# Newton steps of the softmax normalizers on GpSimd, for pairs of units, in a fused attention and mixture-of-experts layer

**Profiler page.** One profiled execution on the slowest core, in us unless ns is written; L12 is line 12 of the kernel. 1 busy time (PEld: TensorE's weight loads), 2 busy tenths in 40 slices (PEclk: granted clock), 3 DMA queues, 4 the chain that ended last, 5 costly groups with the idle time before them and its releaser, 6 DMA issues.

```text
span 1418.1 us, 38040 instructions
## 1 busy us (share of the span) xinstructions
PE 1212.4 (85%) x15776; PEld 820.0 (58%) x15776; DVE 1294.7 (91%) x782; ACT 701.9 (49%) x1342; POOL 998.5 (70%) x808
## 2 busy tenths in 40 slices
PE   4997988888888888888888889888888889888886
PEld 3455655556555655555555556555565556555554
DVE  4545999999999999999998999999999999999997
ACT  2524555555545555555554555455555555555552
POOL 3406777787777777777776677777777777777773
PEclk9898999999999999999998999999999999999998
DMA  2310000000011100000011100000011000000000
GB/s 69 80 68 16 26 32 27 28 24 31 31 41 42 40 32 23 31 24 31 27 44 43 35 29 24 31 27 28 27 37 57 33 32 24 31 29 26 31 17 16
DMA packets 32979, 47.75 MB, mean 34 GB/s; under 512 B 14368, under 2 KB 18592, under 8 KB 32928
## 3 DMA queue, kind: packets, MB, share of 16 engines
q1 hardware_dynamic: 32352, 45.95, 9.5%
q10 hardware_dynamic: 576, 1.06, 0.3%
HBM read 26.03 MB, written 4.19 MB: 21 GB/s over the span
## 4 chain that ended last, share of the span: by engine, by line
DVE 49%; PE 37%; issue 11%; ACT 1%; DMA 1%; DVEq 0%; SPq 0%; ACTq 0%
DVE mx L625 40%; PE scores L805 14%; PE context_bank L831 8%; PE scores L775 8%; DVE normalizers L634 3%; DVE normalizers L631 3%; DVE ex L643 2%; PE scores L757 2%; PE scores L750 1%; PE normalizers L842 1%; DMA x_sb<-x 1%; PE context_bank L739 1%; PE normalizers L739 1%; PE scores L693 0%; PE scores L755 0%
## 5 line engine op out<-in xcount | busy, mean ns | idle before, releaser
L625 DVE TENSOR_REDUCE mx<-scores 128x128 bf16<-128x2048 f32 x256 | 586.2, 2290 | 34.1 <-PE scores L775 22.6
L643 DVE TENSOR_TENSOR ex<-ex,normalizers 128x2048 f32<-128x2048 f32 x256 | 583.4, 2280 | 3.8 <-ACT ln_z L460 1.6
L394 POOL TENSOR_TENSOR hid<-ex 128x512 f32<-128x512 f32 x256 | 326.7, 1276 | 338.8 <-ACT ex L481 314.7
L842 PE MATMUL normalizers<-hid,ident 128*128 128x128 f32 x2048 | 297.8, 289 | 81.8 <-DVE ex L643 81.8
L805 PE MATMUL scores<-mx,neg_ident 128*128 128x512 bf16 x1024 | 273.3, 391 | 94.6 <-DVE mx L625 91.2
L402 POOL TENSOR_TENSOR hid<-hid 128x512 f32<-128x512 f32 x256 | 324.8, 1269 | 20.1
L831 PE MATMUL context_bank<-ex,v_st 128*32 128x128 f32 x8192 | 332.9, 282 | 3.1 <-DVE ex L643 3.1
L842 PEld LDWEIGHTS normalizers<-hid,ident 128*128 128x128 f32 x2048 | 250.3, 193 | 134.5 <-issue 89.6
L397 POOL TENSOR_TENSOR hid<-ex 128x512 f32<-128x512 f32 x256 | 324.2, 1266 | 0.0
L775 PE MATMUL scores<-q_st,k_st 72*128 72x128 bf16 x4096 | 320.3, 221 | 1.5 <-ACT ex L484 0.5
L460 ACT ACTIVATE ln_z<-normalizers 128x128 f32<-128x128 f32 x256 | 71.1, 278 | 453.8 <-PE normalizers L842 453.8
(11 more groups left out here) (110 smaller groups left out, 272.5 us busy)
## 6 DMA issues: line engine op xcount, KB each, us to landing
k_st<-k_parts SPq DMA_DIRECT2D x64, 288.0 KB
v_st<-v_pad SPq DMA_DIRECT2D x64, 256.0 KB, 2.4
q_st<-q_parts SPq DMA_DIRECT2D x48, 96.0 KB
k_parts<-ex SPq DMA_DIRECT2D x12, 128.0 KB, 2.2
q_parts<-ex SPq DMA_DIRECT2D x12, 128.0 KB, 2.2
x_sb<-x SPq DMA_DIRECT2D x4, 256.0 KB, 6.3
out<-hid SPq DMA_DIRECT2D x4, 256.0 KB, 2.6
w_sb<-w ACTq DMA_DIRECT2D x1, 640.0 KB, 7.5
```

The lines of the kernel that those rows point to most:

```text
L394: pool.tensor_tensor(sum2[:, j % 2, 0, :], e[:, 1024:1536], e[:, 1536:2048], ALU.add).then_inc(s_pair, 1)
L625: dve.tensor_reduce(mx[:, par, :], all_heads(par), AX.X, ALU.max).then_inc(s_m, 1)
L643: dve.tensor_tensor(e, e, r, ALU.mult).then_inc(s_p, 1)
L842: ins = pe.matmul(z_of(k), ident[:, :], sum4[:, k % 2, P * h:P * h + P], start=(h == 0), stop=(h == 3))
```

**Starting point.**

| what | value |
| --- | --- |
| time, median of 3 | 1424.45 us (1418.71 to 1426.44) |
| profiled execution: its own time | 1419.94 us |
| its span | 1418.1 us |
| granted clock of TensorE, share of full | 0.979 |
| busy, share of span: TensorE matmuls | 85% |
| VectorE | 91% |
| ScalarE | 49% |
| GpSimd | 70% |
| ScalarE's logarithm of 128 x 128 sums (L460), mean of one | 278 ns |
| ScalarE's exponential of it (L462), mean of one | 309 ns |
| VectorE's Newton steps for four units (L631, L634), mean of one | 699 and 700 ns, 64 of each |

**Reference program.**

```python
def _layernorm(x):                       # eps 1e-5, over the last axis
    return (x - mean(x)) / sqrt(var(x) + eps)

# x: (1, 2048, 128) f32; 16 heads of 8
xn = _layernorm(x)
Q, K, V = proj(Wq, bq), proj(Wk, bk), proj(Wv, bv)          # of xn, (1, 16, 2048, 8)
scores = einsum('bhqd,bhkd->bhqk', Q, K) * (1 / sqrt(8))
attn = softmax(scores, axis=1)                               # over the 16 heads
context = einsum('bhqk,bhkd->bhqd', attn, V)
attention = einsum('bsd,ed->bse', context.transpose(0, 2, 1, 3).reshape(1, 2048, 128), Wo) + bo
# mixture of 8 experts, 2 per token, hidden width 64, and a shared expert of width 128
ffn = sum_e where(token chose e, mlp_e(xn) * mean_weight_e, 0) + mlp_shared(xn)
out = x + attention + ffn
```

**Modification.** The two Newton steps go from VectorE to GpSimd, and work on two units at a time instead of four. ScalarE copies each sum out of PSUM with its sign turned (`z_to_sbuf`), and takes the logarithm from the copy. GpSimd multiplies the negated sums by the rough reciprocals (`newton_product`); ScalarE adds two (`add_two`); GpSimd multiplies by the rough reciprocals again (`newton_reciprocal`); ScalarE copies each refined reciprocal to PSUM (`reciprocal_to_psum`), where VectorE reads it for the multiplication, now of the unit five back. The last five units read it from SBUF. GpSimd's first two additions, of 512 columns each, become one of 1024, which waits for the last of the three exponentials. The context is of the unit seven back, and is added in pieces of one, two and one quarters.

```diff
--- before.py
+++ after.py
@@ -29,6 +29,8 @@
 PAIRS = KT // 2
 EBUF = 8
+LAG = 5
+CTX_LAG = 7
 SCALE = float(1.0 / np.sqrt(DK).astype(np.float32))
@@ -104,7 +107,10 @@
         mx = sb("mx", [P, 2, P], BF16)
         ln_z = sb("ln_z", [P, 2, P])
-        r0 = sb("r0", [P, QS, P])
+        neg_z = sb("neg_z", [P, 2, 2, P])
+        r0 = sb("r0", [P, 2, 2, P])
+        newton = sb("newton", [P, 2 * P])
+        rr = sb("rr", [P, 2, 2, P])
         ex = sb("ex", [P, EBUF, 2048])
@@ -113,7 +119,7 @@
         kf, qf, rest = ex[:, 0, :], ex[:, 1, :], ex[:, 2:4, :]
-        sum2 = hid[:, 0, 0:4, :].rearrange("p (b g) n -> p b g n", b=2)
+        sum2 = hid[:, 0, 0:4, :].rearrange("p (b g) n -> p b (g n)", b=2)
         sum4 = hid[:, 1, 0:2, :]
@@ -177,10 +183,13 @@
         s_quad = sem("quad_sums_ready")
         s_z = sem("z_ready")
+        s_zc = sem("z_copied")
         s_ln = sem("ln_z_ready")
         s_rr = sem("rough_reciprocal_ready")
         s_nw = sem("newton_product_ready")
-        s_r = sem("reciprocal_ready")
+        s_tw = sem("two_added_to_newton_product")
+        s_r = sem("reciprocal_pair_ready")
+        s_rc = sem("reciprocal_copied_to_psum")
         s_p = sem("probs_ready")
@@ -214,7 +223,20 @@
         def z_of(k):
-            return ps_z[:, P * (k % QS):P * (k % QS) + P]
+            return ps_z[:, P * (k % 2):P * (k % 2) + P]
+        def r_of(k):
+            return ps_z[:, P * (2 + k % 2):P * (2 + k % 2) + P]
+        def in_pair(t, k):
+            return t[:, (k // 2) % 2, k % 2, :]
+        def pair_of(t, k):
+            return t[:, (k // 2) % 2].rearrange("p k n -> p (k n)")
         def qk_bank(c, n):
@@ -384,27 +407,49 @@
                                rows_sb[:, D:2 * D].unsqueeze(1).broadcast_to([P, TT, D]), ALU.add
                                ).then_inc(s_xbo, 1)
+            def newton_product(k, count):
+                pool.wait_ge(s_rr, 2 * count)
+                pool.tensor_tensor(newton[:, :], pair_of(neg_z, k), pair_of(r0, k), ALU.mult
+                                   ).then_inc(s_nw, 1)
+            def newton_reciprocal(k, count):
+                pool.wait_ge(s_tw, count)
+                wait(pool, s_rc, min(2 * count - 4, UNITS - LAG) if isinstance(count, int) else 2 * count - 4)
+                pool.tensor_tensor(pair_of(rr, k), newton[:, :], pair_of(r0, k), ALU.mult
+                                   ).then_inc(s_r, 1)
             def step(u0, j, qb, pair, first):
                 u = u0 + j
+                pairs = qb * (PER_BLOCK // 2) + pair * (BODY // 2)
                 e = ex[:, j % EBUF, :]
-                pool.wait_ge(s_e2, u + 1)
-                pool.wait_ge(s_e3, u + 1)
+                if j % 2 == 1:
+                    if exists(u - 3):
+                        newton_product(j - 3, pairs + (j - 3) // 2 + 1)
+                elif exists(u - 4):
+                    newton_reciprocal(j - 4, pairs + (j - 4) // 2 + 1)
+                pool.wait_ge(s_e01, u + 1)
                 wait(pool, s_quad, u - 1)
-                pool.tensor_tensor(sum2[:, j % 2, 0, :], e[:, 1024:1536], e[:, 1536:2048], ALU.add
+                pool.tensor_tensor(sum2[:, j % 2, :], e[:, 0:1024], e[:, 1024:2048], ALU.add
                                    ).then_inc(s_pair, 1)
-                pool.wait_ge(s_e01, u + 1)
-                pool.tensor_tensor(sum2[:, j % 2, 1, :], e[:, 0:512], e[:, 512:1024], ALU.add
-                                   ).then_inc(s_pair, 1)
-                pool.wait_ge(s_pair, 2 * u + 2)
+                pool.wait_ge(s_pair, u + 1)
                 wait(pool, s_z, u - 1)
-                pool.tensor_tensor(sum4[:, j % 2, :], sum2[:, j % 2, 0, :], sum2[:, j % 2, 1, :], ALU.add
-                                   ).then_inc(s_quad, 1)
+                pool.tensor_tensor(sum4[:, j % 2, :], sum2[:, j % 2, 0:512], sum2[:, j % 2, 512:1024],
+                                   ALU.add).then_inc(s_quad, 1)
             pool.wait_ge(s_dn, 4)
             blocks(pool, step)
+            newton_reciprocal(UNITS - 4, UNITS // 2 - 1)
+            pool.wait_ge(s_r, UNITS // 2 - 1)
+            newton_product(UNITS - 2, UNITS // 2)
+            pool.wait_ge(s_p, UNITS - LAG + 1)
+            newton_reciprocal(UNITS - 2, UNITS // 2)
         @block.scalar
@@ -454,12 +499,28 @@
                     act.wait_ge(s_r0, n + 1)
                     act.copy(parts[:, 1, sl], rest[:, n % 2, sl]).then_inc(s_p1, 1)
+            def z_to_sbuf(u, k, done):
+                act.wait_ge(s_z, u + 1)
+                wait(act, s_r, done)
+                act.mul(in_pair(neg_z, k), z_of(k), -1.0).then_inc(s_zc, 1)
+            def add_two(count):
+                act.wait_ge(s_nw, count)
+                act.activation(newton[:, :], newton[:, :], ACT.Identity, bias=two[:, 0:1]).then_inc(s_tw, 1)
+            def reciprocal_to_psum(u, k, count):
+                act.wait_ge(s_r, count)
+                act.copy(r_of(k), in_pair(rr, k)).then_inc(s_rc, 1)
             def rough_reciprocal(u, k):
-                act.wait_ge(s_z, u + 1)
-                act.activation(ln_z[:, k % 2, :], z_of(k), ACT.Ln).then_inc(s_ln, 1)
+                act.wait_ge(s_zc, u + 1)
+                act.activation(ln_z[:, k % 2, :], in_pair(neg_z, k), ACT.Ln, scale=-1.0).then_inc(s_ln, 1)
                 act.wait_ge(s_ln, u + 1)
-                act.activation(r0[:, k % QS, :], ln_z[:, k % 2, :], ACT.Exp, scale=-1.0).then_inc(s_rr, 1)
+                act.activation(in_pair(r0, k), ln_z[:, k % 2, :], ACT.Exp, scale=-1.0).then_inc(s_rr, 1)
             act.preload_act_table_set("natural_log_exp_and_others")
@@ -482,13 +543,23 @@
                 act.wait_ge(s_sub01, u + 1)
                 act.activation(e[:, 0:1024], own_heads(par), ACT.Exp, scale=SCALE).then_inc(s_e01, 1)
+                pairs = qb * (PER_BLOCK // 2) + pair * (BODY // 2)
+                if j % 2 == 1 and exists(u - 3):
+                    add_two(pairs + (j - 3) // 2 + 1)
+                if exists(u - 1):
+                    z_to_sbuf(u - 1, j - 1, pairs + (j - 1) // 2 - 1)
+                if exists(u - LAG):
+                    reciprocal_to_psum(u - LAG, j - LAG, pairs + (j - LAG) // 2 + 1)
                 if exists(u - 1):
                     rough_reciprocal(u - 1, j - 1)
-                if first and j == QS + 1 and not (isinstance(qb, int) and qb == 0):
-                    context_out(u - 2 - QS, qb - 1)
+                if first and j == CTX_LAG - 1 and not (isinstance(qb, int) and qb == 0):
+                    context_out(u - CTX_LAG, qb - 1)
             blocks(act, step)
+            z_to_sbuf(UNITS - 1, UNITS - 1, UNITS // 2 - 2)
             rough_reciprocal(UNITS - 1, UNITS - 1)
+            add_two(UNITS // 2)
             context_out(UNITS - 1, NB - 1)
@@ -624,22 +695,19 @@
                 dve.wait_ge(s_sc, u + 1)
                 dve.tensor_reduce(mx[:, par, :], all_heads(par), AX.X, ALU.max).then_inc(s_m, 1)
-            def reciprocals(u):
-                dve.wait_ge(s_rr, u + QS)
-                rough = r0[:, :, :].rearrange("p k n -> p (k n)")
-                dve.scalar_tensor_tensor(ps_z[:, :], ps_z[:, :], -1.0, rough, ALU.mult, ALU.mult
-                                         ).then_inc(s_nw, QS)
-                dve.wait_ge(s_nw, u + QS)
-                dve.scalar_tensor_tensor(ps_z[:, :], ps_z[:, :], 2.0, rough, ALU.add, ALU.mult
-                                         ).then_inc(s_r, QS)
             def probabilities(u, k):
-                if k % QS == 0:
-                    dve.wait_ge(s_r, u + QS)
-                r = z_of(k).unsqueeze(1).broadcast_to([P, H, P])
+                dve.wait_ge(s_rc, u + 1)
+                r = r_of(k).unsqueeze(1).broadcast_to([P, H, P])
                 e = ex[:, k % EBUF, :].rearrange("p (h n) -> p h n", n=P)
+                dve.tensor_tensor(e, e, r, ALU.mult).then_inc(s_p, 1)
+            def last_probabilities(u):
+                dve.wait_ge(s_r, u // 2 + 1)
+                r = in_pair(rr, u).unsqueeze(1).broadcast_to([P, H, P])
+                e = ex[:, u % EBUF, :].rearrange("p (h n) -> p h n", n=P)
                 dve.tensor_tensor(e, e, r, ALU.mult).then_inc(s_p, 1)
@@ -661,19 +729,14 @@
                 if exists(u + 1):
                     max_over_heads(u + 1, (j + 1) % 2)
-                if exists(u - QS):
-                    dve.wait_ge(s_ln, u)
-                    if j % QS == 0:
-                        reciprocals(u - QS)
-                    probabilities(u - QS, j - QS)
-                if first and j == QS + 1 and not (isinstance(qb, int) and qb == 0):
+                if exists(u - LAG):
+                    probabilities(u - LAG, j - LAG)
+                if first and j == CTX_LAG - 1 and not (isinstance(qb, int) and qb == 0):
                     finish(qb - 1)
             blocks(dve, step)
-            reciprocals(UNITS - QS)
-            for u in range(UNITS - QS, UNITS):
-                probabilities(u, u)
```

(34 more changed lines are left out.)

**After the run.** Faster: a run takes 10.2% less time than it did.

| | before | after |
| --- | --- | --- |
| median of the runs | 1425.45 us (1418.71 to 1427.75) | 1277.15 us (1276.72 to 1278.93) |
| ratio | | 0.898, 95% interval 0.8945 to 0.9008 |
| profiled execution: own time, span | 1419.94, 1418.1 us | 1276.91, 1275.0 us |
| granted clock of TensorE | 0.979 | 0.986 |
| from the first maximum to the last | 1281.7 us | 1139.5 us |

The kernel is 148 us faster, and the prediction said 93. In the profiled executions the span is 143 us shorter, and 142 of these lie in the attention loop, between the starts of the first and the last maximum.

The account below looks back on a forecast made before the run. GpSimd was expected to bound the loop near 4.62 us per unit: 85 us saved from 1424.5, some 4 us charged for the end, about 1340; with VectorE pacing, 1315. It settled between, at 1332 us, range 1312 to 1356.

Parts of the forecast that it names:

- the period of a unit after the change: Attention loop: GpSimd was to set it near 4.62 us instead of an average 4.95, saving 256 x 0.33 = 85 us.
- Its other branch: Attention loop: if VectorE still sets the pace, at 4.52 us per unit, the kernel would take 1315 us.
- The gain of taking the steps off VectorE: Every fourth unit of the attention loop: the change takes 1.61 us off VectorE, 64 x 1.61 = 103 us.
- The estimate for GpSimd: GpSimd per unit: additions 2.5 and 1.27 us, Newton product 0.63; 4.4 us, or 4.5 to 4.7 with gaps between dependent instructions.
- The floor of VectorE: Attention loop: VectorE's maximum and multiplication sum to about 4.57 us; after the change VectorE alone remains at some 4.5 us.
- The TensorE chain: Maximum, subtraction, half context and scores: from 4.55 us per unit to about 4.27, as the first piece of context halves.
- The end: After the loop: five multiplications at 2280 ns instead of four, behind a Newton step crossing two engines, some 4 us more.
- The small loss at the block edges: At the block edges of the loop: a small loss that disappears, set against the longer end; no size given.
- The way to end slower: Late sums hold back ScalarE's next exponentials: 0.5 us over 4.55 per unit, about 1450 us; chance of slower 0.03.

**Why the prediction was wrong in its size.**

The prediction said 1332 us (1312 to 1356), and 1277.15 was measured. It got the direction and the gain of the moved steps right; the time fell outside the range because one term, the period of a unit after the change, was put at 4.62 us, with GpSimd setting it, and came out at 4.39. With 4.62 it reckoned 1340 us, 63 above the measurement, and 256 x 0.23 = 59 us of those are this term. Its other branch, in which VectorE sets the pace at 4.52 us, gave 1315 us and was too slow as well; the 1332 lay between the two.

**The main cause of the measured gain** is that VectorE no longer carries the Newton steps, and that TensorE no longer works off half a context before it hands over the scores. Before, three units of four took 4.55 us, paced by TensorE's order, and one 6.16 us, paced by VectorE; now nearly all take 4.39 or 4.40. The runs separate the two. The changed kernel with the context in halves again took 1309.7 us, where the kernel before took 1419.1 beside it, so the moved steps bring about 110 us; the kernel before with the Newton steps left out altogether took 1309.2 us, which is the same. The order of the context brings the other 33 us. Alone, without the moved steps, that order brought 18 us.

**The gain of taking the steps off VectorE was right.** The prediction reckoned 103 us for it. The two runs just named gave 109 and 110 us against the kernel before.

**The estimate for GpSimd was the step that failed.** The prediction took 2.5 us for the addition of 1024 columns, 1.27 for the second and 0.63 for a Newton product, and added 0.1 to 0.3 us of gaps, which made GpSimd the engine that sets the pace. Measured were 2.36, 1.28 and 0.75 us, and start to start 2.43, 1.24 and 0.72, 4.39 in all: the durations were about right in sum, and the gap of 0.07 us in front of the second addition, which waits for the first, is given back by the other instructions, whose records overlap by 0.02 to 0.04 us each. So it was the gaps of 0.1 to 0.3 us that were not there. The scaling from 512 columns was off in both directions, since an instruction costs a fixed part beside its columns: from 256, 512 and 1024 columns at 755, 1278 and 2357 ns one gets an estimate of 0.2 us and 2.1 ns a column. By it one addition of 1024 costs less than two of 512, and so it is: 2.43 us from its start to the next instruction's, against 2.58; with the two put back the kernel took 1293.6 us, 16 us more. GpSimd does stand at the limit, as was feared; it just doesn't go beyond.

**The floor of VectorE was set too high.** The prediction added the durations of the maximum and the multiplication to about 4.57 us, took VectorE and the TensorE chain to be equally tight before the change, and put VectorE at 4.5 us after it. Back to back these instructions start 2.20 and 2.19 us apart, and the pair costs 4.39. This could be read from the trace before: behind the fourth unit, where VectorE was the limit, the starts are 2.21 and 2.20 us apart.

```profile
717.48 2.29 DVE L643 TENSOR_TENSOR ex<-ex,normalizers 128x2048 f32<-128x2048 f32 x1
719.69 2.28 DVE L625 TENSOR_REDUCE mx<-scores 128x128 bf16<-128x2048 f32 x1
721.89 2.28 DVE L643 TENSOR_TENSOR ex<-ex,normalizers 128x2048 f32<-128x2048 f32 x1
```

So VectorE had 0.14 us to spare in each unit of 4.55, and TensorE's chain alone set that period. The branch of the forecast in which VectorE sets the pace, 1315 us, was too slow for this reason: 256 x 0.13 = 33 of its 38 us.

**The TensorE chain was right in kind.** It was to fall from 4.55 to 4.27 us, by half of the 0.57 us of context in it. In the first units of the changed kernel, where VectorE has no multiplication and TensorE no context, the period is 4.35, and with only 12 of 16 heads multiplied it is 4.36 and the time 1267 us. Two things make it longer than 4.27. The smaller piece of context delays the scores by 0.36 us, not by half of the 0.58 that the larger one did. And the second four of the eight score matmuls now start 0.06 us behind the end of the second exponential, in all of the 229 units read from 200 us on, where they started 0.26 behind it before; with no piece of context at all, in the first units, the period is still 4.35. Because chain, VectorE and GpSimd are within 0.05 us, 0.52 us taken off VectorE bought only 10 us.

**The end and the block edges mattered little.** Some 4 us were charged for the end. From the start of the last maximum to the end of the span it was 28.2 us before and is 29.8 now. The small loss at the block edges that was to disappear did not: less a regular 4.55, 4.55, 4.55 and 6.16 us for every four units before, and 4.40 for every unit now, some 19 us of the loop are left over in both kernels.

**The way to end slower did not occur.** It was that late sums would hold back ScalarE's next exponentials and cost every unit 0.5 us. ScalarE's new copies fit between the sums and the next exponential: its busy share went from 49% to 68%, and the first exponential still starts 0.43 us behind the start of the subtraction in most units. From 200 us on it was later than 0.45 in 35 of 234 units, and in 21 of 237 before; those 35 mostly take 4.43 us instead of 4.40. A threat that the prediction did not name lies elsewhere: with the reciprocal read by VectorE from SBUF instead of from ScalarE's copy in PSUM, the kernel took 1734 us in its one run, more than before the change. The copies into PSUM, at 273 ns each, are what lets the change work at all. With the reciprocal in SBUF the multiplication took 3.13 us instead of 2.28, and the 512-wide addition 3.14 instead of 1.28. The Trainium skill's page "SBUF — State Buffer", section "Who interferes with whom", says that a VectorE instruction with two SBUF inputs contends with a GpSimd instruction that reads SBUF, and this trace agrees.

**The clock of TensorE is a part of why the two changes help each other.** With the context in quarters but the Newton steps still on VectorE, TensorE waited about 1.4 us behind the Newton steps in every fourth unit. In 16 of these places the granted clock fell to the lower level, 1.2 GHz, for a part of the unit that followed; in one of them it was 0.61 over 1.7 us, and the sums took 1.95 us instead of 1.16. That cost some 19 us, where the kernel before lost some 6 in four such places. In the changed kernel TensorE has no such wait: of eleven stretches of 100 us from 150 us on, seven have it busy all the time, and in ten the granted clock is 1.00. The Trainium skill's page "TensorE: Matmul & The Clock Gate", part 1, says that how busy the array has been sets its clock. Within a kernel the traces agree in direction, as the clock fell after waits; between the two kernels they don't, as the one before waited 1.2 to 1.3 us in the same places and paid in only four of them. What decides which of these waits costs clock stays open.

Not tried apart: the multiplication five instead of four units later, the context seven instead of six, and the products on pairs of units instead of four.

**What to carry to other kernels.**

Read an engine's floor from start to start of instructions that run back to back, not from the sum of their durations, and don't add gaps that the trace doesn't show. Estimate a size of instruction from two measured sizes of it, so that the fixed part is seen. When work is moved off the limiting engine, reckon every other limit of the loop to a hundredth of a microsecond: here three stood within 0.05 us, the second part of the change was worth almost twice as much with the first as without it, and relieving VectorE further bought only 10 us. Before two engines are made to work side by side, ask from which memory each operand is read: a copy of 0.27 us on ScalarE, which had room, kept 1.8 us a unit from being lost.

**What was not expected of the hardware.**

- At the end of the changed kernel, where VectorE multiplies with both inputs in SBUF, a GpSimd product of 256 columns took 2.78 us, against 0.76 in the loop. The timeline there:

```profile
1253.71 2.29 DVE L711 TENSOR_TENSOR ex<-ex,rr 128x2048 f32<-128x2048 f32 x1
1253.80 2.78 POOL L421 TENSOR_TENSOR rr<-newton,r 128x256 f32<-128x256 f32 x1
```

- With the multiplication's second input in PSUM, GpSimd at 90% busy did not lengthen it: 2276 ns, against 2280 in the kernel before with GpSimd at 70%.
- Behind a wait of TensorE of 1.45 us the unit took another 1.2 us, with the granted clock at 0.61 for 1.7 us; behind one of 1.36 us in the same loop the clock stayed at 1.00.
